# A recurrent layer on eight cores: the last FFN tile's projection taken by token halves

### What does this kernel compute?

```python
def lowprec_linear(x, w, b, m_bits, bk):      # operands quantised in blocks of 32
    xq = block_quant(x, m_bits, bk)
    wq = block_quant(w, m_bits, bk)
    return jnp.einsum('bsk,nk->bsn', xq, wq) + b

h = lowprec_linear(x, w_fc, b_fc, M_BITS_FC, BLOCK_K)       # 1024 -> 4096
h = jax.nn.gelu(h, approximate=False)
ffn = lowprec_linear(h, w_proj, b_proj, M_BITS_PROJ, BLOCK_K)  # 4096 -> 1024
...
xn = _layernorm(x, axis=-1)
s = _L0_attn_ref(xn, ...)
g = _silu(_L0_ffn_ref(xn, ...))
x = x + s * g
```

### What does the change do?

In the last tile TensorE takes the 32 inner blocks for the token half a = 0 first and then for a = 1, and signals each half (t_last). The s, x and tanh of the last sub-tile (31) get places of their own in h_t, which is free once the last tile is quantised; their loads are issued after those of sub-tile 30, without a wait for a store. VectorE takes t1 of sub-tile 30 ahead of its y, and t1 of sub-tile 31 between v and o of sub-tile 30; the tanh of sub-tile 31 no longer waits for the sum of sub-tile 30.

```diff
--- before.py
+++ after.py
@@ -202,6 +202,8 @@
     sx_ld = sem("sx_ld")
     v_out = sem("v_out")
     out_st = sem("out_st")
+    t_last = sem("t_last")
+    sx31_ld = sem("sx31_ld")
 
     def sb(name, shape, dtype, stack):
         return stack.enter_context(nc.sbuf_tensor(name, list(shape), dtype))
@@ -409,9 +411,12 @@
                 load_sx(e, 2 * i)
             if i + 2 < NT:
                 load_x(e, 2 * i + 5)
+        e.wait_ge(v_int, 4 * NT)
+        e.dma_start(out=last_s(), in_=s_s[128 * (NSUB - 1):128 * NSUB, :]).then_inc(sx31_ld, 16)
+        e.dma_start(out=last_x(), in_=x_h[128 * (NSUB - 1):128 * NSUB, :]).then_inc(sx31_ld, 16)
         store_out(e, NSUB - 2)
-        load_sx(e, NSUB - 1)
-        store_out(e, NSUB - 1)
+        e.wait_ge(v_out, NSUB)
+        e.dma_start(out=out_h[128 * (NSUB - 1):128 * NSUB, :], in_=last_s()).then_inc(out_st, 16)
         e.wait_ge(out_st, 16 * NSUB)
 
     def load_wu(e, n):
@@ -428,6 +433,16 @@
         else:
             e.wait_ge(v_wq, n + 1)
         e.dma_start(out=wdst(u), in_=wqs(n)).then_inc(wq_st[n % 2], 16)
+
+
+    def last_s():
+        return h_t.ap()[:, 0:1024]
+
+    def last_x():
+        return h_t.ap()[:, 1024:2048]
+
+    def last_th():
+        return h_t.ap()[:, 2048:3072]
 
     def load_x(e, n):
         if n == 0:
@@ -795,6 +810,21 @@
                                     start=(t == 0), stop=(t == 31))
         last.then_inc(t_pjc, 1)
 
+
+    def pe_proj_last(e):
+        wp4 = WpjT.ap().rearrange("p (c j n) -> p c j n", c=16, n=64)
+        e.wait_ge(v_u, 2 * NT - 2)
+        for a in range(2):
+            for t in range(32):
+                if a == 0 and t % 8 == 0:
+                    e.wait_ge(v_hq, 4 * (NT - 1) + t // 8 + 1)
+                for nh in range(2):
+                    last = e.matmul(bankB(2 * a + nh),
+                                    hq_t.ap()[:, TT * t + 128 * a:TT * t + 128 * a + 128],
+                                    wp4[:, 8 * nh:8 * nh + 8, t, :],
+                                    start=(t == 0), stop=(t == 31))
+            last.then_inc(t_last, 1)
+
     def pe_ffn(e):
         pe_fc(e, 0)
         pe_xtr(e, 2)
@@ -802,6 +832,9 @@
         for i in range(NT):
             if i + 1 < NT:
                 pe_fc(e, i + 1)
+            if i == NT - 1:
+                pe_proj_last(e)
+                break
             pe_proj_chunk(e, i, 0)
             pe_proj_chunk(e, i, 1)
             if i + 2 < NT:
@@ -925,7 +958,10 @@
         return psB.ap()[:, 1024 * (n % 2):1024 * (n % 2) + 1024]
 
     def dve_y(e, n):
-        e.wait_ge(t_pjc, 4 * (n // 2) + 4)
+        if n >= NSUB - 2:
+            e.wait_ge(t_last, n - NSUB + 3)
+        else:
+            e.wait_ge(t_pjc, 4 * (n // 2) + 4)
         e.scalar_tensor_tensor(psy(n), psy(n), 0.5, bpj_t.ap(), op0=AluOpType.mult,
                                op1=AluOpType.add).then_inc(v_y, 1)
 
@@ -998,14 +1034,25 @@
             if i + 1 < NT:
                 for c in range(1, 4):
                     dve_hq(e, i + 1, c)
-        for n in (NSUB - 2, NSUB - 1):
-            dve_y(e, n)
-        for n in (NSUB - 2, NSUB - 1):
-            dve_u(e, n)
-            dve_t1(e, n)
-            e.drain()
-            dve_v(e, n)
-            dve_o(e, n)
+        n = NSUB - 2
+        dve_t1(e, n)
+        dve_y(e, n)
+        dve_u(e, n)
+        dve_v(e, n)
+        e.wait_ge(sx31_ld, 32)
+        e.scalar_tensor_tensor(last_s(), last_x(), rstd_t.ap()[:, n + 1:n + 2], last_s(),
+                               op0=AluOpType.mult, op1=AluOpType.add)
+        dve_o(e, n)
+        n = NSUB - 1
+        dve_y(e, n)
+        e.wait_ge(s_th, n + 1)
+        e.scalar_tensor_tensor(last_th(), last_th(), 1.0, psy(n), op0=AluOpType.add,
+                               op1=AluOpType.mult).then_inc(v_u, 1)
+        e.drain()
+        e.scalar_tensor_tensor(last_s(), last_s(), nmr_t.ap()[:, n:n + 1], last_th(),
+                               op0=AluOpType.add, op1=AluOpType.mult)
+        e.drain()
+        e.tensor_tensor(last_s(), last_s(), last_x(), op=AluOpType.add).then_inc(v_out, 1)
 
     def dve_nmr(e, n):
         e.wait_ge(p_rstd, n + 1)
@@ -1305,7 +1352,9 @@
                 act_xev(e, 2 * i + 4)
                 act_xev(e, 2 * i + 5)
         act_th(e, NSUB - 2)
-        act_th(e, NSUB - 1)
+        e.wait_ge(v_y, NSUB)
+        e.wait_ge(v_int, 4 * NT)
+        e.activation(last_th(), psy(NSUB - 1), AF.Tanh).then_inc(s_th, 1)
 
     def scalar_program(e):
         act_xnb(e, 0)
```

### What does the profiler show before the change?

One profiled execution on the slowest core, in us unless ns is written; L12 is line 12 of the kernel. 1 busy time (PEld: TensorE's weight loads), 2 busy tenths in 40 slices (PEclk: granted clock), 3 DMA queues, 4 the chain that ended last, 5 costly groups with the idle time before them and its releaser, 6 DMA issues.

```text
span 1545.3 us, 24585 instructions; the slowest of 8 cores (1535.4 to 1545.3 us)
## 1 busy us (share of the span) xinstructions
PE 1325.1 (86%) x8672; PEld 842.7 (55%) x8672; DVE 1048.2 (68%) x1360; ACT 693.6 (45%) x1345; POOL 44.1 (3%) x79
## 2 busy tenths in 40 slices
PE   1238566999999947899999999999999999999964
PEld 1224333545454516756756766765765775775621
DVE  3466778986868423677677677677777778768653
ACT  3583437344344215635635634634643653653400
POOL 1110000000000000000000000000000000000000
PEclk9999557999999968899999999999999999999977
DMA  9969623564646658102113123113112202211211
GB/s 195 211 211 213 148 83 122 177 230 157 222 168 218 209 172 279 36 28 97 55 69 110 42 69 110 55 55 110 72 49 99 96 33 92 96 55 56 83 69 68
DMA packets 50168, 182.34 MB, mean 118 GB/s; under 512 B 5400, under 2 KB 7808, under 8 KB 45952
## 3 DMA queue, kind: packets, MB, share of 16 engines
q1 hardware_dynamic: 36048, 144.08, 27.8%
q0 software_dynamic: 14000, 36.70, 9.5%
HBM read 141.96 MB, written 50.33 MB: 124 GB/s over the span
## 4 chain that ended last, share of the span: by engine, by line
PE 74%; DMA 8%; DVE 5%; ACT 5%; DVEq 3%; issue 2%; SPq 1%; POOL 0%; ACTq 0%; POOLq 0%
PE psB L792 27%; PE psA L774 27%; PE psA L636 5%; DMA xt<-x 4%; PE psB L660 3%; PE psA L660 3%; DMA xa_t<-x 3%; PE psA L501 1%; PE psB L679 1%; DVEq L851 1%; PE psA L758 1%; PE psB L675 1%; DMA out<-s_t 1%; ACT xnb_t L1156 1%; PE psB L560 1%
## 5 line engine op out<-in xcount | busy, mean ns | idle before, releaser
L792 PE MATMUL psB<-WpjT,hq_t 128*128 128x512 bf16 x2048 | 452.0, 381 | 14.2 <-DVE th_t L934 14.2
L774 PE MATMUL psA<-xqT_t,WfcT 128*128 128x256 bf16 x4096 | 456.7, 275 | 8.3 <-ACT xqT_t L1240 5.1
L774 PEld LDWEIGHTS psA<-xqT_t,WfcT 128*128 128x128 bf16 x4096 | 403.8, 99 | 61.9 <-issue 9.0
L792 PEld LDWEIGHTS psB<-WpjT,hq_t 128*128 128x128 bf16 x2048 | 199.8, 98 | 248.5 <-issue 18.5
L1250 ACT ACTIVATE h_t<-psA,bfc_t 128x256 f32<-128x256 f32 x512 | 214.8, 473 | 178.7 <-PE psA L774 172.9
L894 DVE TENSOR_TENSOR acc_t<-acc_t,ab_t 128x512 bf16<-128x512 bf16 x224 | 95.2, 425 | 137.2 <-ACT ab_t L1261 119.9
L916 DVE TENSOR_TENSOR hq_t<-h_t,rsb_t 128x2048 int16<-128x2048 f32 x64 | 146.4, 2288 | 48.9 <-PE psB L792 46.8
L1261 ACT ACTIVATE ab_t<-h_t 128x512 bf16<-128x512 f32 x256 | 160.7, 634 | 5.4 <-DVE acc_t L894 5.4
L1266 ACT ACTIVATE xa_t<-xa_t,nmr_t,rstd_t 128x1024 f32<-128x1024 f32 x32 | 39.6, 1239 | 171.3 <-DMA xa_t<-x 171.3
L848 DVE TENSOR_REDUCE wam<-wst 128x64 f32<-128x2048 f32 x32 | 94.4, 2951 | 0.5 <-issue 0.5
L920 DVE TENSOR_TENSOR hq_t<-hq_t,scb_t 128x2048 bf16<-128x2048 int16 x64 | 78.4, 1225 | 6.2 <-issue 0.4
(11 more groups left out here) (136 smaller groups left out, 1312.7 us busy)
## 6 DMA issues: line engine op xcount, KB each, us to landing
xt<-x SPq DMA_DIRECT2D x32, 512.0 KB, 5.2
wst<-wpjP SPq DMA_DIRECT2D x16, 1024.0 KB, 7.6
wst<-wfcP SPq DMA_DIRECT2D x16, 1024.0 KB, 7.2
s_s<-s_ring POOLq DMA_DIRECT2D x32, 512.0 KB, 4.2
xa_t<-x SPq DMA_DIRECT2D x32, 512.0 KB, 4.0
s_t<-s_s SPq DMA_DIRECT2D x32, 512.0 KB, 3.3
x_t<-x SPq DMA_DIRECT2D x32, 512.0 KB, 4.4
out<-s_t SPq DMA_DIRECT2D x32, 512.0 KB, 2.9
```

The costliest lines, as they stand in the source:

```text
L774: last = e.matmul(psA.ap()[:, 512 * (q % 4) + TT * r: 512 * (q % 4) + TT * r + TT], WfcT.ap()[:, 1024 * t + 128 * s:1024 * t + 128 * s + 128],
L792: last = e.matmul(bankB(2 * a + nh), hq_t.ap()[:, TT * t + 128 * a:TT * t + 128 * a + 128], wp4[:, 8 * nh:8 * nh + 8, t, :], start=(t == 0 ...
```

### What were the times without the change?

| | |
|---|---|
| median of 3 runs | 1544.67 us (1543.77 to 1545.35) |
| the profiled execution's own time | 1546.99 us |
| its span on the slowest core (core 7), shown below | 1545.3 us |
| spans of the eight cores | 1535.4 to 1545.3 us |
| mean granted TensorE clock, cores | 0.937 to 0.942 |
| TensorE matmul busy | 1325.1 us (86%) |
| VectorE busy | 1048.2 us (68%) |
| ScalarE busy | 693.6 us (45%) |
| chain that ended last, share of TensorE | 74% |

### What was expected?

The prediction took the end as bound by TensorE, then a serial 22.4 us epilogue. Of this 6.7 us of one sub-tile and 3.0 us of store remain, 9.7 us, saving 12.7 us: 1544.67 becomes 1532.0 us, range 1529.5 to 1534.8.

### What happened to the run time?

The edit saved 0.98% of the run time.

With the change the kernel takes 1529.25 us (1528.43 to 1530.66, 5 runs), beside 1544.67 us (1543.33 to 1545.76, 5 runs) of the kernel before: a ratio of 0.9902 with a 95% interval of 0.9887 to 0.9916, or 13.0 to 17.5 us. The forecast saving was 12.7 us, the forecast time 1532.0 us; the median lies 0.25 us under the lower end of the range. The profiled execution took 1528.43 us, its span on the slowest core (core 0) is 1526.8 us.

The account below looks back on a forecast made before the run.

Parts of the forecast that it names:

- forecast saving: In the epilogue behind the last matmul: 22.4 us less the remaining 9.7 us saves 12.7 us.
- TensorE's work stays as it is: In the last tile's projection: no matmul added or removed, 128 of the same shape, started by the same wait.
- one sub-tile and its store remain: Behind the last matmul: 9.7 us stay of the 22.4 us in which TensorE is idle.
- The two terms: Behind the last matmul: about 6.7 us for one sub-tile without its 1.28 us product, and 3.0 us for the store.
- The way in which the change might have ended slower: In the last projection: half rate from returning to the same bank costs 24 us, ending near 1556 us; slower 0.02.
- The step that was off: Beside the projection's second half: sub-tile 30 starts near 1508.8, inputs land before 1514, and it finishes near 1518.5.
- its own terms: Sub-tile 30's end: first 64 matmuls near 1508.8, then 8.0 us of sum, tanh and products, plus 1.28 us early product.
- The range: Whole kernel: 1529.5 to 1534.8 us, its uncertainty mostly the scatter of the runs (1543.77 to 1545.35) and of the store.

### Why was the prediction right, and where it was off?

**The cause is the shorter epilogue.** The forecast was that TensorE's work stays as it is and that of 22.4 us behind its last matmul one sub-tile and its store remain, 9.7 us. The trace after shows 9.7 us on the slowest core and 9.5 us on the others, against 22.3 to 22.6 us before. That is 12.7 us, and the change timed a second time gave 12.7 us (ratio 0.9918, 0.9904 to 0.9931). The two terms were 6.5 us from the last matmul to the end of the last add, where 6.7 was forecast, and 2.9 to 3.2 us from there to the end of the span, where 3.0 was; that they add up to 9.7 us to the tenth on the slowest core is chance. The Trainium skill, page "Perfetto Trace Analysis", section "Optimization Strategy", advises to find the gaps of the engine that bounds a stretch and to make the dependencies behind them start sooner. Here the gap was TensorE's 22.4 us of nothing at the end, and the dependency started sooner is the sum of sub-tile 30 (psB * 0.5 + bias), which needs the first 64 matmuls now and not all 128: it started 17.4 to 19.7 us after the first matmul on the eight cores, before 29.3 to 30.8 us.

**It is mainly the early sum, and the two parts overlap.** With the new matmul order and the early sum of sub-tile 30, but the old buffers and VectorE's old order of steps, 11.0 us stayed behind the last matmul (1533.04 us, ratio 0.9914); with buffers of its own for sub-tile 31 and nothing else 15.9 us (1538.42 us, ratio 0.9951); with both 9.5 to 9.7 us. One saves 11.4 us of this epilogue, the other 6.5 us, both together 12.7 us and not 17.9: once sub-tile 30 runs beside TensorE, its store and the next load are hidden too, and the own buffers only let t1 of sub-tile 31 (1.28 us) move off the end. These 1.3 to 1.5 us are read from the traces; between the times of the whole kernels with and without the buffers (ratios 0.9918 and 0.9914 to the kernel before) no difference can be seen.

**The matmul order is free.** The way in which the change might have ended slower, each accumulator bank met every second matmul instead of every fourth, has no cost: with only the order changed the kernel took 1545.65 us beside 1545.47 us, ratio 1.0000 (0.9991 to 1.0009), and the 128 matmuls 29.7 to 30.8 us on the eight cores.

**The step that was off: what starts sub-tile 30, and how early it is done.** The prediction let sub-tile 30 start when the first 64 matmuls end, with its loads landed by then, and finish 4.4 us before the last matmul (its own terms give 4.8: they add up to 1518.1 us, where it says 1518.5). In the trace the load of x started it: t1 stood ahead of the sum in VectorE's order and waited 9.38 us for x, which took 5.8 us instead of 4.27, and sub-tile 30 ended 2.6 us before the last matmul (1514.51 and 1517.10). That t1 waits for x and the sum follows it at once holds on all eight cores in both profiled executions of the change. The late x does not: it took 4.2 to 4.8 us on 12 of these 16 cores and 5.7 or 5.8 us on four, with the same four loads on all, and sub-tile 30 ended 2.2 to 5.6 us before the last matmul. In kernels that issue only two loads there, x took 4.2 to 4.9 us on all 24 cores of three profiled executions; so four loads go with a late x, but on most cores x was not late, and what decided it was not tried. It cost nothing, since VectorE was still waiting for TensorE afterwards on all 16 (2.36 to 5.73 us). In the kernel with the old buffers and the sum first, that wait was 5.95 us on all eight cores.

**The range was too narrow.** It rested on the 1.6 us by which three runs of the kernel before differed, and on the scatter of the store. The first timing of the change saved 15.1 us by its ratio (13.0 to 17.5) and its median of 1529.25 us fell 0.25 us under the range; the second saved 12.7 us (10.7 to 14.8). What differs is when the last projection starts: on the slowest core at 1492.25 us before, at 1487.60 and at 1492.37 us in two executions with the change, with the same 9.5 to 9.7 us behind it. No part of the program ahead of it was changed, and a kernel with only the matmuls reordered started it 2.6 us earlier in its profiled execution, as the mean of eight cores, without being faster over its runs. What makes that start vary was not tried. The first interval does not reach down to 12.7 us; both hold from 13.0 to 14.8 us, so a real surplus of 0.3 to 2.1 us over the epilogue is not excluded.

### What carries over to other kernels?

At the end of a kernel, read the time from the last matmul to the end of the span: here all 22.4 us of it were one serial chain. What of it belongs to a part of the output that could be complete earlier can be moved under the matmuls by reordering the accumulation; here the matmul count stayed, and the reordering cost nothing. Look for overlap before adding two savings: here the early sum hid the store and load that own buffers would have removed, and these buffers were worth 1.3 to 1.5 us of the time behind the last matmul beside it, but 6.5 us without it. Put into the range what the part ahead of the change scatters by, not only the spread of a few runs.

### What did the runs show of the hardware?

Loads issued one right behind the other landed in the order of issue, and two more behind the first two often did not delay them. Two 512 KB loads landed after 3.3 and 4.3 us in the kernel before. With two more issued behind them, the four landed after 4.9, 5.8, 6.5 and 7.5 us on the slowest core of the first profiled execution of the change, but after 3.4, 4.4, 5.1 and 5.9 us on the slowest core of the second; on 12 of the 16 cores of the two the second load took 4.2 to 4.8 us, on four 5.7 or 5.8 us. In that stretch the DMA engines of the core moved up to 426 GB/s, from the DMA view of the kernel after, slowest core of the first execution, 1495 to 1530 us in 40 slices:

```profile
GB/s 0 0 225 375 0 0 0 61 192 398 403 426 412 426 98 0 0 0 0 0 0 0 0 286 314 0 0 0 0 0 0 0 0 112 412 75 0 0 9 0
```

The eighth to fifteenth slices are the four loads, the group ahead of them the store of sub-tile 29, the two groups behind them the last two stores. The Trainium skill, page "DMA: Bandwidth & Descriptors", section "Specifications", gives 435 GB/s as the ceiling of the fabric and about 358 GB/s as the limit of HBM for one core, half of the 716 GB/s of a stack. The trace comes close to the first and goes above the second for some 4 us; what the other core of the stack moved meanwhile is not known.
